# Row maxima of tile 0 written by one-column matmuls and ScalarE, tile 1's on SyncE's queue, loads on one queue, context in halves

### What is the reference?

```python
def attention(X, encoder_output, causal_mask, padding_mask, Wq, bq, Wk, bk, Wv, bv, Wo, bo):
    LQ, LKV, HID, H, G, HD, HPG = 256, 256, 512, 32, 8, 16, 4
    q = X @ Wq.T + bq
    k = encoder_output @ Wk.T + bk
    v = encoder_output @ Wv.T + bv
    q = q.reshape(b, LQ, G, HPG, HD).transpose(0, 2, 3, 1, 4)
    k = k.reshape(b, LKV, G, HD).transpose(0, 2, 1, 3)
    v = v.reshape(b, LKV, G, HD).transpose(0, 2, 1, 3)
    scores = jnp.einsum('bgrqd,bgkd->bgrqk', q, k) / jnp.sqrt(jnp.float32(HD))
    scores = jnp.where(causal_mask | padding_mask, -jnp.inf, scores)
    w = jax.nn.softmax(scores, axis=-1)
    out = jnp.einsum('bgrqk,bgkd->bgrqd', w, v)
    return out.reshape(...) @ Wo.T + bo

def ffn(x, ...):                       # weights rounded to fp8 e4m3
    gate = silu((x @ gate_w) * gate_scale)
    up = (x @ up_w) * up_scale
    return ((gate * up) @ down_w) * down_scale     # 512 -> 1536 -> 512

x = x + tanh(g_xattn) * attention(layernorm(x), ctx, ...)
x = x + tanh(g_ffn) * ffn(layernorm(x), ...)
```

### What does the change do?

Tile 0: `mrow` is no longer one transpose to partitions 0 to 7, but eight matmuls with one column of maxima each as the stationary operand, which write rows 48 and 112 of the PSUM bank; ScalarE then copies the two rows of 512 straight into row 48 and row 112 of `qs` (`nm`), and `sc` waits for ScalarE. Tile 1: the row is still written by DMAs, now issued on SyncE's queue (`put`), each between two slabs. VectorE now stores the negated and scaled maxima in float16 (min of negated scores), the transpose has bfloat16 identity. `Wk` and the columns move from ScalarE's queue to SyncE's; the context is loaded in two halves. Row 48 now is the fourth block's start in the maxima's matmuls too (49 rows instead of 48). The lists of pieces are reordered.

```diff
 SP_ORDER = order("""
-    x c wq sel masks wq wv wo slab slab units kput mput mput rows qput qput slab slab slab slab slab slab
-    slab slab slab slab y y y y
+    x wk c*2 wq cols sel masks wq wv wo slab*2 units kput mput*2 rows qput*2 slab*2 put slab put slab put slab
+    put slab*5 y*4
 """)
 PE_ORDER = order("""
-    warm*18 xT warm*5 xT warm*5 k q*2 spk q*2 warm*2 spq warm*3 q mxh*2 spq q mxh q mxh*2 q spq mxh mrow mxh
-    warmm mxh spq v mxh*2 mrow v mxh sc mxh*2 sc mxh mrow wt mxh sc mxh sc mxg mrow wt*3 mxg sc*2 mxg denT wt*2
-    mxg sc attT sc mxg wt mrow wt mrow mxg denT mxg sc attT sc mxg sc wt sc mrow out*2 mrow wt*3 sc*2 denT wt
-    attT sc*2 x2T wt out wt*2 gu denT gu attT gu out gu*2 down x2T gu*7 down*5
+    warm*18 xT warm*8 xT warm*2 k q*2 spk q*2 warm spq warm*4 spq mxh*2 q*2 mxh*2 q mxh q spq mxh*2 mrow v mxh
+    spq mxh v mxh mrow mxh sc mxh sc mxh*2 mrow sc mxh sc mxh wt*2 mxg mrow wt*2 sc mxg sc denT mxg wt sc mrow
+    mxg sc wt mxg wt*2 mrow mxg sc denT sc mxg wt mrow wt attT mxg sc*2 attT sc out mrow out wt*2 sc*2 wt sc x2T
+    wt*3 denT gu attT gu denT out attT gu out gu*2 down x2T gu*7 down*5
 """)
 ACT_ORDER = order("""
-    ld_ident ld_wk ld_cols warm wk xh ch*2 wq*2 xh gates pad_m kh mask_k wq*2 qh spk qh wv spq_lo wo*2 spq qh*2 spq nm put spq
-    nm put exp*2 nm put exp*2 nm put un exp*3 ath exp nm put un nm put exp ath exp*3 nm put nm put un exp*2 ath
-    exp h2h exp un th*2 ath fh th fh*2 th*2 fh*2 h2h th*2 fh th fh th fh th fh th fh*2
+    ld_ident warm wk ch xh ch wq xh wq gates kh pad_m mask_k qh spk wq qh wq spq_lo wv spq wo qh wo qh spq nm spq
+    nm exp*2 nm exp*2 nm un exp*3 nm exp un nm exp*2 nm ath exp ath exp*2 nm un exp*3 h2h un th ath th fh ath fh
+    th fh th*2 fh*2 h2h th*2 fh th fh th fh th fh th fh*2
 """)
 POOL_ORDER = order("""
-    power1*2 mask_q wql*2 wvl wo cast*2 wo xb cast*7 power2 cast*3 power2 ya*2
+    power1*2 mask_q wql*2 wvl wo cast wo cast xb cast*5 power2 cast*5 power2 ya*2
 """)
...
                 if name == "c":
-                    sp.dma_start(cin[:, :, :], ctx_t).then_inc(ld_c, 16)
+                    sp.dma_start(cin[:, 2 * n:2 * n + 2, :], ctx_t[:, 2 * n:2 * n + 2, :]).then_inc(ld_c[n], 16)
...
+                if name == "put":
+                    sp.wait_ge(nm_done, CHUNKS + n + 1)
+                    if n == 0:
+                        sp.wait_ge(q_put, 32)
+                    for b in range(2):
+                        sp.dma_start(q_m[MAX_ROW:MAX_ROW + 1, n, b, :, :], nm[4 * b:4 * b + 4, n, :]).then_inc(rows_put[n], 16)
...
                     act.wait_ge(mrow_ready, n + 1)
-                    act.activation(nm[:, m, tile(t)], tpb[0:8, 0:P], ACT.Copy, scale=-1.0 / SM).then_inc(nm_done, 1)
-                if name == "put":
-                    t, m = divmod(n, CHUNKS)
-                    act.wait_ge(nm_done, n + 1)
-                    if t == 1:
-                        act.wait_ge(q_put, 32)
-                    for b in range(2):
-                        row = 64 * b + 3 * HD
-                        to = q_m[3 * HD:3 * HD + 1, m, b, :, :] if t else qs[row:row + 1, 0, 4 * m:4 * m + 4, :]
-                        act.dma_start(to, nm[4 * b:4 * b + 4, m, tile(t)]).then_inc(rows_put[n], 16)
+                    if t == 0:
+                        for b in range(2):
+                            row = 64 * b + MAX_ROW
+                            last = act.activation(qs[row:row + 1, 0, 4 * m:4 * m + 4, :].rearrange("p i q -> p (i q)"), tpb[row:row + 1, :],
+                                                  ACT.Copy)
+                        last.then_inc(nm_done, 1)
+                    else:
+                        act.activation(nm[:, m, :], tpb[0:8, 0:P], ACT.Copy).then_inc(nm_done, 1)
...
-                        last = dve.tensor_tensor_reduce(junk[:, n % 2, i, :], mxb[:, b, L * i:L * (i + 1)], mask_q[:, t, :], 1.0,
-                                                        -3.4e38, ALU.add, ALU.max, mx[:, t, g // 2, at:at + 1])
+                        last = dve.tensor_tensor_reduce(junk[:, n % 2, i, :], mxb[:, b, L * i:L * (i + 1)], mask_q[:, t, :], -1.0 / SM,
+                                                        3.4e38, ALU.add, ALU.min, mn[:, t, g // 2, at:at + 1])
...
                     small_free(name, n)
-                    pe.transpose(tpb[0:8, 0:P], mx[:, t, m, :], ident[:, :]).then_inc(mrow_ready, 1)
+                    pe.wait_ge(ident_ready, 1)
+                    if t == 0:
+
+                        for i in range(4):
+                            for b in range(2):
+                                row, at = 64 * b + MAX_ROW, 4 * b + i
+                                last = mm(tpb[row:row + 1, tile(i)], mn[:, 0, m, at:at + 1], ident_b[:, :],
+                                          start=True, stop=True)
+                        last.then_inc(mrow_ready, 1)
+                    else:
+                        mm(tpb[0:8, 0:P], mn[:, 1, m, :], ident_b[:, :], start=True, stop=True).then_inc(mrow_ready, 1)
...
                     if g % 2 == 0:
-                        pe.wait_ge(rows_put[n // 2], 32)
+                        if t == 0:
+                            pe.wait_ge(nm_done, g // 2 + 1)
+                        else:
+                            pe.wait_ge(rows_put[g // 2], 32)
```

More of the change, by code:

```diff
@@ L13 @@
 KV = G * HD
+MAX_ROW, STACK = 2 * HD, 3 * HD + 1
 CHUNKS = D // P
@@ L65 @@
+    wt*3 denT gu attT gu denT out attT gu out gu*2 down x2T gu*7 down*5
 """)
 ACT_ORDER = order("""
-    ld_ident ld_wk ld_cols warm wk xh ch*2 wq*2 xh gates pad_m kh mask_k wq*2 qh spk qh wv spq_lo wo*2 spq qh*2 spq nm put spq
-    nm put exp*2 nm put exp*2 nm put un exp*3 ath exp nm put un nm put exp ath exp*3 nm put nm put un exp*2 ath
-    exp h2h exp un th*2 ath fh th fh*2 th*2 fh*2 h2h th*2 fh th fh th fh th fh th fh th fh*2
+    ld_ident warm wk ch xh ch wq xh wq gates kh pad_m mask_k qh spk wq qh wq spq_lo wv spq wo qh wo qh spq nm spq
@@ L70 @@
+    nm exp*2 nm exp*2 nm un exp*3 nm exp un nm exp*2 nm ath exp ath exp*2 nm un exp*3 h2h un th ath th fh ath fh
+    th fh th*2 fh*2 h2h th*2 fh th fh th fh th fh th fh th fh*2
 """)
 DVE_ORDER = order("""
-    stats1*2 ln1 wk ln1 xl cl*2 columns wq xl wq gates kl mask_m spk ql*2 spq_hi mx*3 ql mx*3 ql mx*5 v mx*11 atT
-    mx*2 atl mx*4 atT mx*2 atl mx*2 x2 stats2 atT ln2 atl h2l atT ga ff ga atl ff fl ga fl ff x2 fl stats2 ga ff
-    ln2 ga ff fl*2 h2l ga ff ga fl ff ga ff fl ga ff fl ga ff fl ga fl ff ga fl ff y fl y*3
+    stats1*2 ln1 wk cl ln1 xl cl wq columns xl wq gates kl mask_m spk ql*2 spq_hi mx*4 ql mx ql mx*4 v mx*11 atT
@@ L75 @@
+    mx*8 atT mx*2 atl mx*2 atl x2 stats2 ln2 h2l atT ga atl ff atT ga ff fl atl fl ga ff x2 fl stats2 ga ff ln2
+    ga fl ff fl h2l ga ff ga fl ff ga fl ff ga fl ff ga fl ff ga fl ff ga fl ff fl y*4
 """)
 POOL_ORDER = order("""
-    power1*2 mask_q wql*2 wvl wo cast*2 wo xb cast*7 power2 cast*3 power2 ya*2
+    power1*2 mask_q wql*2 wvl wo cast wo cast xb cast*5 power2 cast*5 power2 ya*2
 """)
@@ L160, in xattn_ffn @@
         va = sb("va", [P, TT, G, 32], f32)
-        mx, junk = sb("mx", [P, TT, CHUNKS, 8], f32), sb("junk", [P, 2, 2, L], bf16)
-        nm = sb("nm", [8, CHUNKS, L], f16)
+        mn, junk = sb("mn", [P, TT, CHUNKS, 8], f16), sb("junk", [P, 2, 2, L], bf16)
+        nm = sb("nm", [8, CHUNKS, P], f16)
         un, rden, att = sb("un", [P, 2, D], f32), sb("rden", [P, 2, 16], f32), sb("att", [P, 2, 2 * P], f32)
@@ L185, in xattn_ffn @@
         gu_banks += [quad[:, 2, :], quad[:, 3, :], mxb[:, 0, :], mxb[:, 1, :], quad[:, 2, :], quad[:, 3, :]]
-        ld_x, ld_c, ld_wk, ld_wv, ld_wo = (sem(f"ld_{n}") for n in ("x", "c", "wk", "wv", "wo"))
+        ld_x, ld_wk, ld_wv, ld_wo = (sem(f"ld_{n}") for n in ("x", "wk", "wv", "wo"))
+        ld_c = [sem(f"ld_c{i}") for i in range(2)]
         ld_wq = [sem(f"ld_wq{i}") for i in range(2)]
@@ L215, in xattn_ffn @@
         m_ready, m_free, mrow_ready = sem("m_ready"), sem("m_free"), sem("mrow_ready")
-        nm_done, rows_put = sem("nm_done"), [sem(f"rows_put{i}") for i in range(TT * CHUNKS)]
+        nm_done, rows_put = sem("nm_done"), [sem(f"rows_put{i}") for i in range(CHUNKS)]
         t_ready, exp_done, w_ready, un_done = sem("t_ready"), sem("exp_done"), sem("w_ready"), sem("un_done")
@@ L282, in _ @@
                     sp.dma_start(masks_u8[:, :], masks_in).then_inc(ld_masks, 16)
+                if name == "wk":
+                    sp.dma_start(st_wk[:, :, :], Wk_t).then_inc(ld_wk, 16)
+                if name == "cols":
+                    sp.dma_start(cols[:, :], cols_in).then_inc(ld_cols, 16)
                 if name == "wv":
@@ L390, in _ @@
                     act.dma_start(ident[:, :], ident_in).then_inc(ld_ident, 16)
[L391 to L394, removed]
                 if name == "warm":
@@ L398, in _ @@
                 if name == "ch":
-                    act.wait_ge(ld_c, 16)
+                    act.wait_ge(ld_c[n], 16)
```

(18 more changed lines are left out.)

### Where does the old version spend its time?

How to read it: one execution, slowest core, us unless ns; L and a number is a source line. 1 busy time by engine, 2 the same in 40 slices (tenths; PEclk the granted TensorE clock), 3 DMA queues, 4 the chain that set the end, 5 groups by cost and what they waited for, 6 DMA issues and landing times.

```text
span 115.8 us, 2819 instructions; the slowest of 8 cores (111.3 to 115.8 us)
## 1 busy us (share of the span) xinstructions
PE 94.9 (82%) x1124; PEld 62.9 (54%) x1126; DVE 64.4 (56%) x236; ACT 49.6 (43%) x99; POOL 41.7 (36%) x44
## 2 busy tenths in 40 slices
PE   5955899998205996499529999899999999999980
PEld 1323566545002334164305548659978699995870
DVE  0065998698700768167871406521789645876331
ACT  2206879953100654057306534854443435464000
POOL 4012298999913986555400002940001000000500
PEclk9999999999965699999985599999999999999998
DMA  1989999999999999999920000000000000000121
GB/s 34 245 274 277 347 331 320 266 174 212 234 194 230 401 380 293 308 310 348 357 109 2 6 0 1 6 0 6 3 0 6 0 0 6 0 0 6 43 93 45
DMA packets 5996, 16.98 MB, mean 147 GB/s; under 512 B 672, under 2 KB 3232, under 8 KB 5792
## 3 DMA queue, kind: packets, MB, share of 16 engines
q1 hardware_dynamic: 5424, 16.39, 48.5%
q10 hardware_dynamic: 560, 0.43, 1.6%
HBM read 14.70 MB, written 0.52 MB: 131 GB/s over the span
## 4 chain that ended last, share of the span: by engine, by line
PE 60%; DMA 24%; ACT 6%; ACTq 3%; issue 2%; DVE 2%
DMA qs<-nm 13%; PE mxb L846 12%; PE quad L862 9%; DMA ws<-in_Wk_t 7%; PE quad L846 6%; PE quad L777 4%; DMA q_m<-nm 4%; PE avb L794 4%; PE quad L760 3%; ACTq L457 3%; ACT ws L461 3%; PE avb L687 3%; PE mxb L819 2%; PE tpb L687 2%; PE quad L819 2%
## 5 line engine op out<-in xcount | busy, mean ns | idle before, releaser
L565 DVE CUSTOM_DVE_ANT_0 junk<-mxb,mask_q 128x256 bf16<-128x256 f32 x64 | 23.4, 420 | 14.4 <-PE mxb L726 9.6
L461 ACT ACTIVATE ws<-quad 128x1024 f32<-128x1024 f32 x16 | 16.1, 1025 | 21.2 <-PE quad L767 15.3
L337 POOL TENSOR_TENSOR rs<-ve,mhalf 128x1 f32<-128x1 f32 x4 | 2.4, 611 | 33.6 <-DVE ve L500 33.6
L760 PE MATMUL quad<-mask_k,ident_b 128*128 128x512 bf16 x16 | 5.7, 443 | 9.1 <-DMA qs<-nm 9.1
L658 PE MATMUL mxb<-warm_pe 128*128 128x512 bf16 x32 | 9.8, 458 | 1.4 <-POOL warm_pe L319 1.3
L862 PE MATMUL quad<-wd,f_hl 128*128 128x256 fp8e4 (+1 forms) x72 | 10.7, 308 | 0.0
L794 PE MATMUL avb<-ws,va 128*32 128x128 f32 x256 | 9.5, 285 | 0.4 <-ACT ws L461 0.3
L862 PEld LDWEIGHTS quad<-wd,f_hl 128*128 128x128 f16 x72 | 6.9, 98 | 3.1
L485 ACT ACTIVATE th<-mxb,tanh_s 128x128 f32<-128x128 f32 x16 | 5.0, 363 | 8.5 <-PE mxb L846 8.5
L379 POOL TENSOR_TENSOR xin<-xin,xb 128x256 f32<-128x256 f32 x2 | 1.5, 777 | 18.9 <-DVE xin L636 18.9
L794 PEld LDWEIGHTS avb<-ws,va 128*32 128x32 f32 x256 | 6.6, 112 | 2.9 <-issue 1.6
(11 more groups left out here) (149 smaller groups left out, 221.3 us busy)
## 6 DMA issues: line engine op xcount, KB each, us to landing
st_f<-in_gate_w SPq DMA_DIRECT2D x3, 768.0 KB, 15.5
st_f<-in_up_w SPq DMA_DIRECT2D x3, 768.0 KB, 17.9
st_f<-in_down_w SPq DMA_DIRECT2D x2, 768.0 KB, 13.2
st_wq<-in_Wq_t SPq DMA_DIRECT2D x2, 512.0 KB, 10.6
st_wo<-in_Wo_t SPq DMA_DIRECT2D x1, 1024.0 KB, 13.6
st_wq<-in_gate_w SPq DMA_DIRECT2D x1, 768.0 KB, 12.1
st_wo<-in_up_w SPq DMA_DIRECT2D x1, 768.0 KB, 14.3
st_wq<-in_down_w SPq DMA_DIRECT2D x1, 768.0 KB, 13.1
```

What stands on the lines that cost most here:

```text
L461: act.activation(ws[:, n % WS, :, :, :].rearrange("p b j q -> p b (j q)"), quad[:, score_banks(n), :], ACT.Exp, scale=1.0 / SSC).then_inc( ...
L565: last = dve.tensor_tensor_reduce(junk[:, n % 2, i, :], mxb[:, b, L * i:L * (i + 1)], mask_q[:, t, :], 1.0, -3.4e38, ALU.add, ALU.max, mx[ ...
L760: mm(quad[:, banks.start + b, :].rearrange("p (k i q) -> p k i q", k=2, i=2), ident_b[:, :], mask_k[:, :, :].rearrange("p k (o q) -> p k o ...
```

### What were the times without the change?

| what | value |
|---|---|
| time, median of 3 runs | 117.98 us (117.52 to 119.29) |
| the profiled execution, its own time | 117.9 us |
| its span on the slowest core (core 6) | 115.8 us (others 111.3 to 114.7) |
| PE busy | 94.9 us, 82% of the span |
| DVE busy | 64.4 us, 56% |
| ACT busy | 49.6 us, 43% |
| POOL busy | 41.7 us, 36% |
| DMA on the chain that ended last | 24% of the span |
| mean of one exp on ACT, 128x1024 (L461), x16 | 1025 ns |
| mean of one maximum on DVE, 128x256 (L565), x64 | 420 ns |
| landing of a 768 KB slab, median from issue | 12.1 to 17.9 us |

### What was predicted before the run?

TensorE bounds the kernel from about 20 us wherever fed, row DMAs where not. Gains 9.0 + 1.6 - 2 + 2 + 1 = 11.6 us, less 0.6 for added work, give 11.0 us: 107.0 us, range 103.0 to 112.0.

### What happened to the run time?

Faster: a run takes 10.5% less time than it did.

| | before | changed |
|---|---|---|
| time, median (range) | 118.64 us (117.52 to 119.45) | 106.28 us (104.72 to 106.48) |
| ratio | 1 | 0.8953, 95% interval 0.8686 to 0.922 |
| span of the profiled execution, slowest core | 115.8 us | 104.4 us (others 98.4 to 102.3) |
| PE busy | 94.9 us, 82% | 92.7 us, 89% |
| ACT busy | 49.6 us, 43% | 54.6 us, 52% |

The kernel is faster by a tenth. Some executions of a kernel come out over 1.5% slower than its others or with one half of the cores held back; a ratio leaves these out, and where too few others are left the text gives the median and the range alone. Two corrections to the text ahead of the prediction: the maximum's row in the changed stacks is `MAX_ROW`, 2 x 16 = row 32 (and 96), not rows 48 and 112, with the last 16 rows of the block behind it; and the one-column matmuls write rows 32 and 96 of the bank.

The account below looks back on a forecast made before the run.

Parts of the forecast that it names:

- Tile 0's rows held TensorE, 9.0 us of idleness to go: Score stretch: without tile 0's row DMAs, nearly all of TensorE's 9.0 us idle for those rows should go.
- The estimate of 0.6 us a copy: Tile 0's rows: each 512-element ScalarE copy estimated at 0.6 us, about 1.5 us from maxima to row instead of 8.4.
- Tile 1's row DMA lands in 3 to 4 us and half of its wait goes: Tile 1's row DMA between slabs: 3 to 4 us to landing, perhaps half of its 3.3 us idle time goes.
- The 1.6 us booked for it: The gain entered in the sum for tile 1's idle time, perhaps half of 3.3 us.
- The clock, 2 of 3 us back: TensorE's slow clock after the last gap, costing some 3 us, should mostly go with less idle time: 2 us gained.
- New waits on VectorE, 2 us given back: VectorE's 64 maxima and other pieces follow closer, so new waits on them cost 2 us.
- Front, 1 us sooner: At the front, Wk right behind x on one queue should land about 1 us earlier than its 8.65 us.

### Why was the prediction right, and where it missed?

The kernel went from 118.64 to 106.28 us, ratio 0.895 (0.869 to 0.922); 107.0 us was forecast. The main cause was forecast too: TensorE stood idle for the rows of maxima. That the sum came so near is in part luck: the terms that missed went both ways, and the gain came of three parts together where the sum had mainly one.

- **Tile 0's rows held TensorE, 9.0 us of idleness to go: right as a wait, wrong as a term to be added.** Before, TensorE stood idle 9.1 us for them on the slowest core (3.4 to 6.5 us on the others); after, not at all, and the first scores started 6.5 us sooner. As a term of the slowest core's time, 9.0 us was too much even so: the next core had a span only 1.1 us shorter and waited 6.5 us. With tile 0's rows alone put back on DMAs the kernel took 113.15 us against a before of 117.11 (ratio 0.970), some 8 us more than the changed kernel, with 8.5 us from issue to landing. But with tile 0's rows alone made by copies, and all else as before, it took 114.53 us (0.978): 2.6 us. The estimate of 0.6 us a copy was right (two took 1.19 us), but they saved ScalarE little: two copies take 1.19 us, where the short copy and the two issues took 1.45 to 2.0 us. How near ScalarE was to its limit showed when it issued eight such DMAs on top of the copies with nobody waiting for them: 110.29 us (108.48 to 113.10), 3.7 to 5.5 us more by its lowest time and its median.
- **Tile 1's row DMA lands in 3 to 4 us and half of its wait goes: nearly right, but its weight was far under-priced.** It landed in 2.2 to 3.95 us. TensorE's wait for it went from 1.1 to 3.2 us (mean 2.0) to 0.6 to 2.3 us (mean 1.2), less than half of it, and on the slowest core not at all (2.2 and 2.3 us). The 1.6 us booked for it was read off the kernel before. With tile 1's rows issued by ScalarE again and the slabs running free, the kernel took 113.18 us (ratio 0.969): once tile 0 is fast, tile 1's rows are needed in the thick of the slabs' traffic, and TensorE waits 5.2 to 7.1 us for them. That it is the traffic and not ScalarE's issue time is shown: with ScalarE issuing them and each slab held until they had landed, it took 106.28 us against 117.41 (ratio 0.905); with the slabs released at the same moment as the rows, 115.76 against 118.26 (0.979).
- **A term was missing: the lists.** The prediction booked nothing for the reordered lists. With only these as before (and the loads at the front, which by themselves changed nothing that shows), the kernel took 115.12 us against 118.26, ratio 0.973. The forecast treated idle times as terms that add; they don't. Each of the three parts (tile 0's rows, tile 1's queue, the lists) undone by itself gives back 8 to 9 us of a gain of 12, so any two of them bring some 3% (ratios 0.969 to 0.973) and all three 10.5%. In each of the three kernels with two parts TensorE still has gaps in the same stretch: 4.8 to 7.4 us for tile 0's rows, 5.2 to 7.1 us for tile 1's, or, with the old lists, 0.7 to 2.5 us for tile 1's and stalls of 0.9 to 3.1 us. Only the old and the new lists were run; whether lists fitted to each pair of parts would do better was not tried.
- **The clock, 2 of 3 us back: right in kind, and about right in size** (some 2 us of the busy time of that stretch on the slowest core, by subtraction). Before, every core ran 13.7 to 20.5 us at 1.2 GHz of 2.4, falling within or right behind waits for rows; after, seven of eight never fell before the last matmuls, and the slowest for 3.4 us behind its 2.3 us wait for tile 1's rows. In the kernel with tile 0's DMAs put back, dummy matmuls in the 7 us gap kept the clock at 1.00 and took 2.5 us off the mean span, 108.9 to 106.4 us, though the rows came no sooner. The Trainium skill ("TensorE: Matmul & The Clock Gate", Terms) puts the penalty at the throttled time times one minus the ratio of clocks; for the 6.8 to 20.5 us at half clock of the kernel that was filled that is an estimate of 3.4 to 10.2 us. The run's 2.5 us is under it. Part of the reason is that TensorE stood idle for 0.9 to 6.5 us of the half-clock time; the rest stays open.
- **New waits on VectorE, 2 us given back: missed.** TensorE waited 0.2 us for the maxima. What came back was 1.2 to 1.6 us without a releaser in the gate matmuls, on four of eight cores.
- **Front, 1 us sooner: missed.** Wk landed in 4.5 us instead of 8.6, and the chain then ran through Wq's 9.05 us. With the front put back the ratio is 0.896, as good as unchanged.

The main cause of the measured outcome: TensorE no longer stands idle between the first maxima and the first gate matmul (13.5 us before, 11.3 of them for row DMAs, and 2.8 us after; the stretch shrank by 14.0 us), because no row of maxima has to come through DMA engines full of weights: tile 0's don't use them, tile 1's go ahead of the slabs, and the lists put work over what is left. Without any one of the three two thirds of the gain are lost. How much of the lists' share is which piece's place was not tried.

The Trainium skill ("DMA: Bandwidth & Descriptors", Queues, rings and completion order) says that SyncE's and ScalarE's queues each have one ring on each of the same 16 engines. The traces agree: a row on the other queue is not ahead of the slab. Its landing took 3.3 to 4.6 us with one slab released at the same moment, 4.8 to 7.4 us with five, and 2.4 to 3.75 us with the slabs held until the rows had landed.

### What carries over to other kernels?

A row of 1 KB that is needed soon should not meet megabytes in flight: keep it off the DMA engines, or hold the bulk until it has landed, whichever queue it is on. When several waits overlap in one stretch, price them together: removing one alone may show a fifth of the gain, and undoing one of the whole may cost two thirds of it. Where a gap can't be closed, fill it with dummy matmuls, since part of its price is the clock behind it (2.5 us of mean span here). And before work is moved to another engine, look at what room that engine has left in the same stretch.

### What did the runs show of the hardware beyond that?

TensorE stood still in the middle of a run of independent matmuls with nothing to wait for: 0.6 to 4.7 us on six cores of the kernel with tile 0's part alone, 1.2 to 1.6 us in the gate matmuls of four cores of the changed kernel. In the former, core 2:

```profile
35.27 1.25 PE L811 MATMUL avb<-ws,va 128*32 128x128 f32 x35
...
40.08 1.01 PE L811 MATMUL avb<-ws,va 128*32 128x128 f32 x10 [3.56 <-issue]
```

In all ten of these stalls, one 16 KB packet of the instruction queue began 1.9 to 3.1 us ahead of the end of the stall (at 37.5 to 38.0 us in this one), while slabs were in flight. On cores 1 and 2 of the changed kernel such a packet began at 58.5 to 59.5 us, near the first gate matmuls, and nothing stood still, so the packet alone is not enough. The Trainium skill ("Runtime: NRT & Kernel Launch", Instruction fetch mechanics) says that an engine's code is streamed in blocks of 16 KiB and that this is mostly hidden. The packet's size agrees; if these stalls are code loading, it was not hidden here. That it is the cause is inferred from this coincidence and was not tested.

Also, a one-row copy by ScalarE of 512 elements took 0.60 us, and a DMA's issue on ScalarE 0.58 us and more, so even where nobody waits for it a DMA of 1 KB costs the issuing engine as much as copying the row by hand. In the kernel that did both:

```profile
26.52 1.19 ACTq L469 DMA_DIRECT2D spare<-qs  x2
...
28.87 1.19 ACT L460 ACTIVATE qs<-tpb 1x512 f16<-1x512 f32 x2
```
